# Attention stage of a graph network: more pipeline steps, buffers of their own depths, indices read in place

## What was changed

All parts of the attention loop are written out by group, each with its own waits. GpSimd reads the indices from the sorted array, unrolled, instead of from copies. The parts are 0 to 5 steps behind instead of 0 to 3, in another order on each engine; buffers have their own depths, the score banks are three instead of four, and the picked maxima get a PSUM bank of their own. The masks on ScalarE signal once instead of twice. The first part of the file also allocates more semaphores for other stages, which they do not use.

```diff
+GROUPS = T // G
+DEEP = 10
...
-            PR = 4
-            ibuf = [sb(st2, f"att_index{b}", [P, G], U32) for b in range(BUFS)]
-            hot = [sb(st2, f"att_onehot{b}", [P, G, P], BF16) for b in range(BUFS)]
-            KV = [sb(st2, f"att_kv_rows{b}", [P, G, 2 * F]) for b in range(BUFS)]
...
+            PR = 3
+            DH_, DK, DO, DA, DM = 7, 8, 6, 5, 3
+            hot = [sb(st2, f"att_onehot{b}", [P, G, P], BF16) for b in range(DH_)]
+            KV = [sb(st2, f"att_kv_rows{b}", [P, G, 2 * F]) for b in range(DK)]
...
+            gap = [sb(st2, f"att_gap{b}", [P, G, HEADS]) for b in range(2)]
...
+            pM = ps(st2, "p_att_maxima", [P, BANK])
             pO = ps(st2, "p_att_sums", [P, BANK])
...
                 def _(pool):
-                    with pool.Fori(0, ROUNDS) as i:
-                        for b in range(BUFS):
-                            pool.wait_ge(indexed, i * BUFS + b + 1)
-                            pool.sem_inc(go, 1)
-                            for t in range(G):
-                                pool.indirect_dma_start(
-                                    out=KV[b][:, t, :], out_offset=None, in_=d["kv"],
-                                    in_offset=bass.IndirectOffsetOnAxis(ap=ibuf[b][:, t:t + 1], axis=0))\
-                                    .then_inc(gathered[b], 16)
+                    for g in range(GROUPS):
+                        if g >= DK:
+                            pool.wait_ge(msg_taken, g - DK + 1)
+                        for t in range(G):
+                            pool.indirect_dma_start(
+                                out=KV[g % DK][:, t, :], out_offset=None, in_=d["kv"],
+                                in_offset=bass.IndirectOffsetOnAxis(ap=s["idx_src"][:, g * G + t:g * G + t + 1], axis=0))\
+                                .then_inc(gathered[g % DK], 16)
...
-                        stage(indices, i, k, 0)
-                        stage(maxima, i, k, 2, range(0, G // 2))
-                        stage(gaps, i, k, 3)
-                        stage(onehots, i, k, 0)
-                        stage(messages, i, k, 3)
-                        stage(scores, i, k, 1)
-                        stage(maxima, i, k, 2, range(G // 2, G))
-                        stage(maxima_parts, i, k, 2)
+                    for i in range(GROUPS + LAST_LAG):
+                        stage(messages, i - 5)
+                        stage(maxima, i - 3, range(0, G // 2))
+                        stage(gaps, i - 4)
+                        stage(onehots, i)
+                        stage(maxima, i - 3, range(G // 2, G))
+                        stage(maxima_parts, i - 3)
+                        stage(scores, i - 1)
...
-                        stage(exponentials, i, k, 3)
-                        stage(masks, i, k, 0)
-                        stage(parts, i, k, 1)
-                        stage(keep_sums, i, k, 3)
-                        stage(keep_maxima, i, k, 2)
+                    for i in range(GROUPS + LAST_LAG):
+                        stage(keep_maxima, i - 4)
+                        stage(parts, i - 2)
+                        stage(exponentials, i - 4)
+                        stage(keep_sums, i - 5)
+                        stage(masks, i)
...
                     def pick_q(g, tiles):
                         if tiles[0] == 0:
+                            pe.load(regs, s["dcol"][0:1, 0, g * G:(g + 1) * G])
+                            pe.wait_ge(masks_made, g + 1)
+                            if g >= 1:
+                                pe.wait_ge(parts_ready, g)
...
-                        for t in range(G // 2):
-                            stage(masked_scores, i, k, 2, t)
-                            if t == G // 2 - 1:
-                                stage(pick_maxima, i, k, 3)
-                            stage(pick_q, i, k, 1, (2 * t, 2 * t + 1))
-                        for t in range(G // 2, G):
-                            stage(masked_scores, i, k, 2, t)
-                            if t == G // 2 + 1:
-                                stage(turn_onehots, i, k, 0)
-                        stage(add_up, i, k, 3)
-                        stage(turn_parts, i, k, 1)
-                        stage(load_columns, i, k, 0)
+                    for i in range(GROUPS + LAST_LAG):
+                        stage(masked_scores, i - 3, 0)
+                        stage(masked_scores, i - 3, 1)
+                        stage(pick_maxima, i - 4)
+                        stage(masked_scores, i - 3, 2)
+                        stage(turn_parts, i - 2)
+                        stage(masked_scores, i - 3, 3)
+                        stage(add_up, i - 5)
+                        stage(masked_scores, i - 3, 4)
+                        stage(pick_q, i - 1, range(0, 4))
+                        stage(masked_scores, i - 3, 5)
+                        stage(pick_q, i - 1, range(4, G))
+                        stage(masked_scores, i - 3, 6)
+                        stage(turn_onehots, i)
+                        stage(masked_scores, i - 3, 7)
```

More of the change, by code:

```diff
@@ L151, in build @@
         }
-        s["moved"] = {name: [ctx.enter_context(nc.semaphore(f"{name}_moved{b}")) for b in range(BUFS)]
-                         for name in ("sort", "rel1", "rel2", "sum", "flow", "att")}
+        deep = {"rel1": DEEP, "rel2": DEEP, "att": 8, "sum": 6}
+        s["moved"] = {name: [ctx.enter_context(nc.semaphore(f"{name}_moved{b}")) for b in range(deep.get(name, BUFS))]
+                      for name in ("sort", "rel1", "rel2", "sum", "flow", "att")}
         with ExitStack() as with_records:
@@ L1318, in attention_layer @@
         with ExitStack() as st2:
-            PR = 4
-            ibuf = [sb(st2, f"att_index{b}", [P, G], U32) for b in range(BUFS)]
-            hot = [sb(st2, f"att_onehot{b}", [P, G, P], BF16) for b in range(BUFS)]
-            KV = [sb(st2, f"att_kv_rows{b}", [P, G, 2 * F]) for b in range(BUFS)]
-            OT = [sb(st2, f"att_onehot_turned{b}", [P, G, P], BF16) for b in range(BUFS)]
-            away = [sb(st2, f"att_mask{b}", [P, G, P], BF16) for b in range(BUFS)]
-            prod = sb(st2, "att_products", [P, G, F])
[L1326 to L1330, removed]
+            PR = 3
+            DH_, DK, DO, DA, DM = 7, 8, 6, 5, 3
+            hot = [sb(st2, f"att_onehot{b}", [P, G, P], BF16) for b in range(DH_)]
+            KV = [sb(st2, f"att_kv_rows{b}", [P, G, 2 * F]) for b in range(DK)]
+            OT = [sb(st2, f"att_onehot_turned{b}", [P, G, P], BF16) for b in range(DO)]
+            away = [sb(st2, f"att_mask{b}", [P, G, P], BF16) for b in range(DA)]
+            prod = sb(st2, "att_products", [P, G, F])
+            sc = [sb(st2, f"att_scores{b}", [P, 3, G, HEADS]) for b in range(5)]
+            partT = [sb(st2, f"att_parts_turned{b}", [3 * G * HEADS, P], BF16) for b in range(3)]
+            gap = [sb(st2, f"att_gap{b}", [P, G, HEADS]) for b in range(2)]
+            msg = [sb(st2, f"att_messages{b}", [P, 3, G, OW]) for b in range(DM)]
+            tm = [sb(st2, f"att_tile_max{b}", [P, 3, G, HEADS]) for b in range(3)]
             pOT = ps(st2, "p_att_onehot", [P, 2 * BANK], BF16)
@@ L1334, in attention_layer, with stage @@
             pR = [ps(st2, f"p_att_scores{t}", [P, BANK]) for t in range(PR)]
+            pM = ps(st2, "p_att_maxima", [P, BANK])
             pO = ps(st2, "p_att_sums", [P, BANK])
-            (indexed, hot_ready, go, ot_done, ot_copied, q_done, vs, parts_ready, parts_turned, parts_copied,
-             score_done, max_ready, rows_done, gap_ready, e_ready, msg_ready, o_done, o_copied, max_kept, go_pe,
+            (hot_ready, ot_done, masks_made, q_done, vs, parts_ready, parts_turned, parts_copied,
+             score_done, max_taken, rows_done, gap_ready, e_ready, msg_taken, o_done, o_copied, max_kept,
              tparts_ready, mparts_ready, ts, mst) = (
                 sem(st2, f"attp_{n}") for n in
-                ("indexed", "hot_ready", "waits", "ot_done", "ot_copied", "q_done", "steps", "parts_ready",
-                 "parts_turned", "parts_copied", "score_done", "max_ready", "rows_done", "gap_ready", "e_ready",
-                 "msg_ready", "o_done", "o_copied", "max_kept", "tensor_waits",
+                ("hot_ready", "ot_done", "masks_made", "q_done", "steps", "parts_ready",
+                 "parts_turned", "parts_copied", "score_done", "max_taken", "rows_done", "gap_ready", "e_ready",
+                 "msg_taken", "o_done", "o_copied", "max_kept",
                  "max_parts", "message_parts", "max_steps", "message_steps"))
             gathered = s["moved"]["att"]
-            stage = stages(ROUNDS)
+            LAST_LAG = 5
+            def stage(function, g, *more):
+                if 0 <= g < GROUPS:
+                    function(g, *more)
             with nc.Block() as block:
@@ L1362, in _, with onehots @@
                     VS = 3
[L1364 to L1369, removed]
+                    def onehots(g):
```

(106 more changed lines are left out.)

42 lines of the change are left out of this document (16 added, 26 removed).

## The program it belongs to

```python
q = (x @ Wq).reshape(N, N_HEADS, D_HEAD)          # N 3125, 4 heads of 8
k = (x @ Wk).reshape(N, N_HEADS, D_HEAD)
v = (x @ Wv).reshape(N, N_HEADS, D_HEAD)
scores = jnp.einsum('ehd,ehd->eh', q[dst], k[src]) * inv_sqrt_d
m = jax.ops.segment_max(scores, dst, num_segments=N)
e = jnp.exp(scores - m[dst])
denom = jax.ops.segment_sum(e, dst, num_segments=N)
msg = jax.ops.segment_sum(e[:, :, None] * v[src], dst, num_segments=N)
attn_out = msg / jnp.maximum(denom, 1e-16)[:, :, None]
return x + attn_out.reshape(N, N_HEADS * D_HEAD) @ Wo
```

## Where the time went without the edit

| | |
|---|---|
| time, median of 3 | 4812.47 us (4811.49 to 4828.77) |
| the profiled execution: time / span | 4816.01 us / 4814.2 us |
| granted TensorE clock over the span | 0.657 |
| busy, share of the span: PE / DVE / ACT / POOL | 48% / 39% / 10% / 53% |
| from 4250 to 4350 us, in the attention stage: PE / DVE / ACT / POOL | 55.25 / 55.93 / 17.72 / 45.20 us |

### Profiler output for the unedited kernel

The page is one execution under the profiler, slowest core; times in us unless marked ns, Lnnn a source line. Parts: engine busy times, 40 slices in busy tenths (PEclk is TensorE's granted clock), DMA queues, the critical chain, the costliest instruction groups (busy, mean ns, idle before and its releaser), DMA issues. The chain is left out here.

```text
span 4814.2 us, 58568 instructions
## 1 busy us (share of the span) xinstructions
PE 2290.2 (48%) x20164; PEld 1767.7 (37%) x20301; DVE 1896.2 (39%) x6164; ACT 473.9 (10%) x1072; POOL 2549.4 (53%) x2544
## 2 busy tenths in 40 slices
PE   1300003323353323335555599888898555555552
PEld 0100003323343323334545455555555344444341
DVE  8000001111121111135545566665664455555557
ACT  0000000000000000000000022222221111111110
POOL 4777775666636666644554344444442544444430
PEclk9555555555555555556667699999998666666665
DMA  3211111000020000020000100000000100000010
GB/s 89 63 8 7 7 8 48 11 12 12 11 65 20 12 12 12 11 20 16 16 16 16 13 10 9 9 9 9 9 9 5 21 16 17 16 16 17 18 15 4
DMA packets 122959, 85.86 MB, mean 18 GB/s; under 512 B 75092, under 2 KB 109016, under 8 KB 122456
## 3 DMA queue, kind: packets, MB, share of 16 engines
q0 software_dynamic: 80160, 46.17, 7.6%
q1 hardware_dynamic: 42552, 36.17, 2.6%
HBM read 54.41 MB, written 27.29 MB: 17 GB/s over the span
## 5 line engine op out<-in xcount | busy, mean ns | idle before, releaser
L596 POOL DMA_INDIRECT rel_rows<-message_table,rel_index x880 | 840.4, 955 | 509.3 <-issue 271.2
L628 PE MATMUL rel_acc<-rel_rows,rel_onehot 128*128 128x32 f32 x1760 | 394.3, 373 | 856.7 <-issue 543.5
L628 PEld LDWEIGHTS rel_acc<-rel_rows,rel_onehot 128*128 128x128 f32 x1760 | 402.8, 324 | 848.2 <-issue 848.0
L1000 POOL DMA_INDIRECT flow_x<-node_table,flow_index x440 | 424.6, 965 | 531.4 <-DVE flow_index L1015 423.0
L1355 POOL DMA_INDIRECT att_kv_rows<-kv_table,att_index x440 | 417.9, 950 | 515.0 <-DVE att_index L1366 390.3
L360 POOL DMA_INDIRECT sorted_edges<-scatter_rows,scatter_index x425 | 505.5, 1189 | 131.8 <-issue 128.8
L1137 PE MATMUL flow_acc_bwd<-flow_onehot_j,flow_by_q 128*128 128x309 bf16 (+1 forms) x2503 | 557.3, 336 | 9.1 <-issue 0.4
L796 POOL DMA_INDIRECT sum_rows<-node_table,sum_index x320 | 309.6, 967 | 293.2 <-DVE sum_index L819 200.2
L607 DVE COPY rel_index<-message_indices 128x8 uint32<-128x8 uint32 x110 | 22.9, 208 | 1028.5 <-remote 981.5
L829 DVE TENSOR_SCALAR sum_source_onehot<-sum_sources,sum_node_numbers 128x384 bf16<-128x384 f16 x1000 | 235.1, 313 | 270.0 <-remote 250.7
L1391 DVE TENSOR_REDUCE att_tile_max<-p_att_scores 128x4 f32<-128x512 f32 x440 | 281.1, 684 | 129.9 <-remote 83.7
(11 more groups left out here) (247 smaller groups left out, 3836.2 us busy)
## 6 DMA issues: line engine op xcount, KB each, us to landing
message_table<-message_rows SPq DMA_DIRECT2D x50, 320.0 KB, 2.1
rel_rows<-message_table,rel_index POOLq DMA_INDIRECT x880
flow_x<-node_table,flow_index POOLq DMA_INDIRECT x440
att_kv_rows<-kv_table,att_index POOLq DMA_INDIRECT x440
sorted_edges<-scatter_rows,scatter_index POOLq DMA_INDIRECT x425
sum_rows<-node_table,sum_index POOLq DMA_INDIRECT x320
sorted_edges<-records SPq DMA_DIRECT2D x1, 4400.0 KB, 12.0
records<-sorted_edges SPq DMA_DIRECT2D x1, 4400.0 KB, 13.0
```

Of the source, the lines that this page charges most:

```text
L596: pool.indirect_dma_start(out=rows[b][:, t, :], out_offset=None, in_=table, in_offset=bass.IndirectOffsetOnAxis(ap=ibuf[b][:, t:t + 1], ax ...
L628: last = pe.matmul(acc[:, bass.ds(col, F)], hot[b][:, t, :], rows[b][:, t, :], start=False, stop=True, skip_group_check=True)
L1000: pool.indirect_dma_start(out=X[b][:, t, 0:F], out_offset=None, in_=d["nodes"], in_offset=bass.IndirectOffsetOnAxis(ap=ibuf[b][:, t:t + 1] ...
```

## Timing with the edit

Run time went up by 0.58%.

The changed kernel took 4841.91 us (median of 12 executions, 4831.58 to 4863.66), the kernel before 4815.63 us in the same comparison: ratio 1.0058, 95% interval 1.0041 to 1.0074. It is slower by about half a per cent. The profiled execution has a span of 4846.9 us, against 4814.2 us before.

What follows compares the result with a forecast made beforehand. A loop through the index copy bound groups at 16.7 us; without it, GpSimd's 10.0 us plus 1.3 us of waits gives 11.3 us. 55 x (16.7 - 11.3) = 297 us saved, less 23 us fill: 4540 us, 8 in 10 between 4465 and 4680.

Steps and rivals of the forecast that it cites:

- The loop through the index copy: Attention stage: index copy, gathers, products, maxima, next copy bound a group at 16.67 us; dropping the copy removes this loop.
- The overlap: Attention stage, loop gone: GpSimd's 10.0 us per group remains as the bound, VectorE and TensorE just below it.
- The pause that was set aside: VectorE's unexplained wait before the gap: 217.4 us in 47 groups, 4.6 us each; if kept, 13.9 us per group, about 4690 us.
- The way to lose that the forecast named: Pause belongs to gathers in flight; every group pays 8.6 us on top of 9.3 us: 17.9 us, about 4910 us.
- Splitting the chain over more steps: Attention loop: more steps and a PSUM bank for the maxima take the gap-exponential-messages latency out of one step; 11.3 us per group.
- waits in order: Allowance of 1.3 us per attention group on top of GpSimd's 10.0 us, giving 11.3 us.
- The two added steps of fill: Attention stage: two more pipeline steps to fill cost 23 us, taken off the 297 us saved.

## Afterwards

### Why the prediction was wrong

It forecast 4540 us, for groups of 11.3 us in place of 16.7 us. The time was 4841.91 us, and groups in the middle of the stage took 17.2 us, as they had before.

**The main cause of the outcome.** While GpSimd's indirect gathers follow one another, TensorE's results are delivered late (below: the hold). In the changed kernel its semaphores rise up to 7.9 us after the record of the matmul ends in the middle of the stage, and up to 39.7 us after it during the 64 gathers at the start. GpSimd needs 10 us per group for its eight gathers, before the change as after it, and TensorE's work has to be delivered in what is left. With the gathers replaced by plain loads of the same size from SyncE, the changed kernel took 4508.53 us, no semaphore of TensorE was late, and a group took 11.9 us; with one gather of eight kept, it took 4565.6 us. (The kernel before took 4756.04 us on that chip.) The change moved the gathers, and didn't remove any.

**Why it is slower rather than the same.** The change lets GpSimd run eight groups ahead. In the middle of the stage this wins nothing, but at the start 64 gathers follow one another, and in the 85 us from 3755 us TensorE issued 80 matmuls where the old kernel issued 434. The first sums come 121.9 us after the first one-hot instead of 59.3. Against these 62.6 us the early end of the gathers gives back 27.5 us, since the last groups run without them. With five buffers in place of eight the start was 33.8 us shorter and the end 15.3 us longer.

**The loop through the index copy, "the loop is gone".** This was the step that failed first. The forecast read 16.67 us from one index copy to the next as a chain: copy, gathers, landing, products, maxima, next copy. The times fit, but the chain wasn't what set them: the change took the copy away, GpSimd ran up to eight groups ahead, and a group still took 17.2 us. Nor does the chain forbid a short group: the old kernel, its index copy and its loop kept, but with plain loads, took 9.2 us per group and 4390.77 us in all. (Those loads also take the gathers' 10 us out of the loop, so this run alone wouldn't clear it.) The idle time of GpSimd before a gather, put down to the index copy, was GpSimd waiting for a VectorE that waited for TensorE.

**The overlap, "what remains is the slowest engine".** The forecast let TensorE's 9.2 us per group run beside GpSimd's 10.0 us. It hardly does: with the loop gone GpSimd still stood idle for 7.4 us per group (332.4 us in 45 waits), until a buffer came free behind TensorE's late results. The gathers' 10 us and the 7.2 us after them add up to the 17.2 us.

**The pause that was set aside.** The forecast named 217.4 us of waits of VectorE, before it subtracts the picked maxima (the gap), that it couldn't explain, 4.6 us per group, and priced them at 150 us beside the main sum if they stayed as they were. They were the symptom. In the old kernel's trace VectorE was waiting for picked maxima whose matmuls had ended by the record at 4315.58 us and were delivered at 4322.64 us. The way to lose that the forecast named, a pause that belongs to gathers in flight and is paid in every group, was right in kind. Its price was not: it was 4910 us, by adding 8.6 us to VectorE's 9.3 us, and the outcome was 4841.91 us, since the hold was already paid in most groups before.

**Splitting the chain over more steps.** The forecast took GpSimd's 10.0 us and 1.3 us for waits in order, 11.3 us per group. Without the hold the new order took 11.9 us. That the numbers are near is luck: with plain loads GpSimd issues nothing, and the 11.9 us are VectorE and TensorE waiting for each other. And the 11.3 us were set against the held pace of the old order. Freed in the same way, the old order took 9.2 us with VectorE busy for 97.25 of 100 us, and the new one has VectorE at 75.62. The new order as a whole is a loss of 2.7 us per group, which the hold hides; that the added steps are what loses it wasn't shown.

**The two added steps of fill, 23 us.** The start grew by 62.6 us. With plain loads in both, the new order's start is 12.2 us longer than the old one's (40.7 against 28.5), so the steps by themselves cost about half of the term. The rest of the 62.6 us comes with the gathers: 33.8 us of it went away with five buffers in place of eight, and even that kernel issues 40 gathers in a row.

### What to carry to other kernels

When an engine waits for a result whose instruction ended long before by its record, compare the record with the time at which the semaphore rose, and with what another engine was doing in between, before any chain through that wait is believed. Check the rise against the instruction that waits for it too, since the trace lacks some rises. A prefetch that is deeper than the stage needs isn't free when the transfers themselves slow another engine: here they cost most where they came in one unbroken run. Test a pipeline's order with the disputed transfers taken out on both sides; here the old order was better by 2.7 us per group, which the profiles with the gathers in them, at 17.2 us for both, don't show.

### What the runs showed of the hardware

Indirect gathers issued by GpSimd, eight in a row, delay TensorE in this stage, and plain loads of the same bytes by SyncE do not: 66 of 264 matmul semaphores were over 0.5 us late with the gathers, none of 370 with the loads (none of 488 in the old order). One gather per group delayed none of 368, and a group took the same 11.9 us as with none. Half the bytes per gather changed a group by 0.4 us, so the number of gathers or of their rows matters, and the bytes hardly. After 64 gathers in a row the semaphores of TensorE that had been held, one of them for 39.7 us, rose together at 3842.2 to 3842.5 us, some 10 us after the last gather had been issued.

The Trainium skill states in "SBUF — State Buffer", section "Who interferes with whom": "PE and ACT never wait on anyone." That sentence is about ports of SBUF, and no run here shows whether a port is what holds TensorE. Read more widely, that TensorE waits for no other engine's work, it doesn't hold in this stage: its results came up to 7.9 us late beside the gathers, and the measurement decides.

TensorE's records ran ahead of what was finished by some 30 matmuls: between the record of the last matmul that adds up messages and the rise of its semaphore 30 more were issued (5 + 12 + 5 + 4 + 2 + 2 in the timeline of one group), in the end only two per 1.4 us. The Trainium skill gives TensorE a queue of 64 instructions ("TensorE: Matmul & The Clock Gate", section "Architectural detail: the array is 16× 32×32, not 1× 128×128"); 30 matmuls with a weight load each are 60, so the trace agrees.

Open: what it is in a gather that holds TensorE, and whether a plain DMA issued by GpSimd would do it too; neither was tried. The hold is not the same everywhere: the flow stage of this kernel also gathers by index from GpSimd, four in a row, and there TensorE is busy for 216 of 250 us (3000 to 3250 us of the changed kernel), with 23 of 173 semaphores late, by at most 2.0 us.
